# Hybrid layer on one core: decay products from GpSimd to ScalarE, the doubled residual from the mixer to the down sweeps, and the weight splits, loads and banks of the gated MLPs in another order

### What is the reference?

```python
def reference(...):                       # x: (1, 2048, 512), all float32
    h = x + mamba2(rmsnorm(x, ln1_w), ...)
    x = layernorm(x + h + (silu(h2 @ gate_w.T) * (h2 @ up_w.T)) @ down_w.T)   # h2 = rmsnorm(h, ln2_w), inner width 1792
    x = layernorm(x + (silu(x @ W_gate.T) * (x @ W_up.T)) @ W_down.T)          # inner width 1376

def mamba2(...):                          # 4 heads of 128, state 128, chunks of 128 tokens
    z, xs, Bs, Cs, dt = split(x @ w_in.T)
    xs, Bs, Cs = split(silu(causal_conv4(concat(xs, Bs, Cs)) + conv_b))
    dt = softplus(dt + dt_bias);  a = dt * -exp(A_log);  cs = cumsum(a)      # inside a chunk
    att = (C @ B.T) * where(tril, exp(cs[q] - cs[k]), 0)
    y = att @ (xh * dt) + (C @ S_prev) * exp(cs) + D * xh                     # S: the running state
    return (y * silu(z)) @ w_out.T
```

### What does the change do?

- Decay products: ScalarE makes `at_hi` and `at_lo` in place of GpSimd, one activation with a scale per partition for each head (8 per chunk). For the second chunk of a tile they stand right behind the exponentials of its first slot; for the first chunk of the next tile they stand in the second slot, behind the split of y, ahead of three evacuations and four silus of the projection, and wait for the last step of softplus.
- The doubled residual leaves the mixer, with its store and its scratch tensor. The phases of the first MLP load h1 and x, and GpSimd adds them near the end of each sweep.
- In the phases the second sweep accumulates in the other set of banks, the first unit of the next phase then takes the first sweep's; ScalarE's high parts of the weights move behind the second silu of a unit, GpSimd's low parts one unit later; layer norm's small steps are spread; loads and stores move; some tiles start at multiples of 512 bytes.

```diff
@@ -73,6 +73,7 @@
 CONV_STEPS = CONV_G * (TAPS - 1)
 H1_STEPS = 2 + 3 * NEWTON
 LN_STEPS = CPF + 8 + 3 * NEWTON
+LN_SMALL = LN_STEPS - CPF
 
 
 PAR_CONVW = 0
@@ -95,7 +96,7 @@
     first, last = [0], []
     for F in FS:
         last.append((first[-1] + F - 1) % 2)
-        first.append(last[-1])
+        first.append(1 - last[-1])
...
@@ -133,12 +134,16 @@
     return sum(sorted(set(FS), reverse=True)[:KINDS[ph] // NS]) + g - U0[ph]
 
 
+def sweep_banks(ph, s):
+    return 1 - LAST_SET[ph] if s == 0 else LAST_SET[ph]
+
+
 def step0(ph):
     return 2 * U0[ph]
 
 
 def pair_steps(ph):
-    return (2, 5, 8, 11) if FS[ph] == F_MLP else (1, 3, 5, 7)
+    return (2, 5, 8, 10) if FS[ph] == F_MLP else (1, 3, 5, 7)
 
...
 def build(nc, x, params, ln_rows, w_in, w_out, w_gu, w_dn, out):
     h1_dram = nc.dram_tensor("h1_scratch", [L, DM], F32, kind="Internal").ap()
-    xh_dram = nc.dram_tensor("xh_scratch", [L, DM], F32, kind="Internal").ap()
     x2_dram = nc.dram_tensor("x2_scratch", [L, DM], F32, kind="Internal").ap()
...
-    ring_at = place[0] = (place[0] + 63) // 64 * 64
+    ring_at = place[0] = (place[0] + 511) // 512 * 512
     slot_hi = [sb(f"slot{s}_hi", [BLOCKS, 2, P], F32R, ring_at + SLOT_BYTES * s) for s in range(SLOTS)]
     slot_lo = [sb(f"slot{s}_lo", [BLOCKS, 2, P], F32R, ring_at + SLOT_BYTES * s + SLOT_BYTES // 2)
...
@@ -294,11 +298,13 @@
     u2 = [sb(f"u2_{i}", [HALF]) for i in range(2)]
     u3 = [sb(f"u3_{i}", [HALF]) for i in range(2)]
     sg = [sb(f"sg{i}", [HALF]) for i in range(2)]
-    a_lo = [sb(f"a_lo{i}", [HALF], F32R) for i in range(STEP_BUFS)]
     assert place[0] <= mid_at, (place[0], mid_at)
     place[0] = mid_at
+    xr = [sb(f"xr{i}", [DM]) for i in range(CPF)]
     prod = [sb(f"prod{i}", [2, HALF]) for i in range(2)]
+    place[0] = (place[0] + 511) // 512 * 512
     a_hi = [sb(f"a_hi{i}", [HALF], F32R) for i in range(STEP_BUFS)]
+    a_lo = [sb(f"a_lo{i}", [HALF], F32R) for i in range(STEP_BUFS)]
...
@@ -427,8 +433,6 @@
 
                 sp.wait_ge(h1_ready, i.of(CPT, c + 1))
                 sp.dma_start(rows(h1_dram, i, T1, c), h1b[c][:]).then_inc(h1_out[c], 16)
-                sp.wait_ge(xh_ready, i.of(CPT, c + 1))
-                sp.dma_start(rows(xh_dram, i, T1, c), xres[c][:]).then_inc(xh_out[c], 16)
...
             def mixer_slot(i, c, first=False, ahead=True):
                 if ahead and c == 0:
@@ -440,7 +444,6 @@
                     store_h1(i.next(-1), c)
 
                     sp.wait_ge(h1_out[c], i.of(16))
-                    sp.wait_ge(xh_out[c], i.of(16))
                 sp.dma_start(xres[c][:], rows(x, i, T1, c)).then_inc(xres_in[c], 16)
...
@@ -510,8 +513,9 @@
                 n = 2 * ph + s
                 r = token_row(ph % NS, s, c)
                 reached(sp, y_out[c], 16 * n)
-                dram = xh_dram if normed(ph) else x2_dram
-                sp.dma_start(res[c][:], dram[r:r + P, :]).then_inc(res_in[c], 16)
+                sp.dma_start(res[c][:], source(ph)[r:r + P, :]).then_inc(res_in[c], 16)
+                if normed(ph):
+                    sp.dma_start(xr[c][:], x[r:r + P, :]).then_inc(xr_in[c], 16)
...
-                            sp.wait_ge(xh_out[c], 16 * NT1)
...
@@ -550,14 +553,11 @@
                     if f >= F - 3:
                         sp.wait_ge(gate1_full, g)
                         load_downs(ph, f - (F - 4))
-                    if ph and f == 4:
+                    store_act(g)
+                    if ph and f == F - 2:
                         for c in range(CPF):
                             store_y(ph - 1, 1, c)
-                    store_act(g)
-                    if f == 5:
-                        for c in range(CPF):
...
                     if f == F - 3:
@@ -569,13 +569,16 @@
                         if s == 0 and f == 0:
                             sp.wait_ge(gate1_full, U0[ph] + F)
                             load_downs(ph, 4)
+                        if s == 0 and f == 4:
+                            for c in range(CPF):
+                                load_res(ph, 0, c)
                         if n + RAW_BUFS < 2 * F:
                             load_act(ph, (n + RAW_BUFS) // F, (n + RAW_BUFS) % F)
                         if s == 0 and ph < NPH - 1:
                             for j in range(2):
-                                if f == pair_steps(ph)[j]:
+                                if f == pair_steps(ph)[j] + 2:
                                     load_pair(ph + 1, j + 2)
-                        if s == 1 and f == 5:
+                        if s == 1 and f == 9:
                             for c in range(CPF):
                                 store_y(ph, 0, c)
                             for c in range(CPF):
@@ -757,6 +760,8 @@
...
+                if u == 0 and ph:
+                    pe.wait_ge(res_ready, CPF * (2 * ph - 1))
                 if u == 1 and ph:
                     pe.wait_ge(res_ready, CPF * 2 * ph)
                 if u >= 2:
...
@@ -792,9 +797,12 @@
                 for c in range(CPF):
                     if f == 0 and s == 0:
                         pe.wait_ge((silu0_done, u2_ready, prod0_ready, prod1_ready)[c], U0[ph] + F - 1)
+                    elif f == 0 and ph < NPH - 1:
+                        pe.wait_ge(hf0_lo, PAIRS * (ph + 2))
+                        pe.wait_ge(hfx_lo, PAIRS * (ph + 2))
                     elif f == 0:
-                        pe.wait_ge(res_ready, CPF * 2 * ph + c + 1)
-                    psum = bank[UNIT_BANKS[1 - LAST_SET[ph]][c]]
+                        pe.wait_ge((silu0_done, u2_ready, prod0_ready, prod1_ready)[c], UNITS)
+                    psum = bank[UNIT_BANKS[sweep_banks(ph, s)][c]]
...
+            def decay_inputs(i, c, b):
+
+                act.wait_ge(dt_step, i.of(DT_STEPS, DT_STEPS))
+                reached(act, e_full, i.of(CPT, c))
+                for at, das in ((at_hi, das_hi), (at_lo, das_lo)):
+                    for h in range(H):
+                        col = c * H + h
+                        op = nc.scalar.activation(at[:, h, :], tri[:], ACT.Copy,
+                                                  scale=das[b][:, col:col + 1].bitcast(F32))
+                    op.then_inc(at_ready, 1)
+
             def load_exp_table(n):
 
                 reached(act, exp_table, n - 1)
@@ -933,14 +952,23 @@
                     elif not first:
                         y_high(i.next(-1), CPT - 1)
 
+                def split_y_and_decay():
+                    split_y()
+                    if c:
+                        decay_inputs(i.next(), 0, 1 - parity(i))
+
+                if c == 0 and not last:
+                    decay_inputs(i, 1, parity(i))
                 if last:
                     split_y()
                     square_h1(i, c)
+                    if c < CPT - 1:
+                        decay_inputs(i, c + 1, parity(i))
                     for j in (2 * c, 2 * c + 1):
                         high_of_pair(0, j)
                         high_of_sums(0, j)
                 else:
-                    projection(i.next(), c, split_y)
+                    projection(i.next(), c, split_y_and_decay)
                     if not (first or i.first == 0):
...
                 nc.scalar.activation(u2[g % 2][:], b1[:], ACT.Copy).then_inc(p1_copied, 1)
                 if ph == 0 and u < 2:
                     y_or_square(u)
-                if u and u + 2 < F:
-                    high_of_weights(g + 2)
-                if u == 0 and ph:
-                    for v in range(2):
-                        if last_down(ph - 1, v) + 5 >= FS[ph - 1]:
-                            high_of_weights(g + v)
                 if u == F - 1:
                     for n in range(2):
                         high_of_act(ph, n)
@@ -1053,7 +1075,7 @@
...
                 nc.scalar.activation(sg[g % 2][:], b1[:], ACT.Silu).then_inc(silu0_done, 1)
                 act.wait_ge(gate1_ready, g + 1)
                 nc.scalar.activation(b4[:], b4[:], ACT.Silu).then_inc(silu1_done, 1)
-                if u == 0 and ph:
+                if u + 2 < F and (u or ph):
                     high_of_weights(g + 2)
...
                     for f in range(F):
@@ -1084,7 +1106,7 @@
                     if s == 0 and f == pair_steps(ph)[j] + 1:
                         high_of_sums(ph + 1, j)
                 for v in range(2):
...
                 win_high(k)
             projection(Tile(0), 0, lambda: sum_squares(Tile(1)))
             projection(Tile(0), 1)
+            act.wait_ge(consts_ready, 5)
+            decay_inputs(Tile(0), 0, 0)
             for c in range(CPT):
...
                 high_of_norm(Tile(1), c)
             for c in range(CPT):
@@ -1379,8 +1403,11 @@
                 for c in range(CPF):
                     n = 2 * ph + s
                     dve.wait_ge(acc_full, CPF * n + c + 1)
-                    dve.wait_ge(res_in[c], 16 * (n + 1))
```

(167 more changed lines are left out.)

2 lines of the change are left out of this document (1 added, 1 removed).

### What did one profiled run look like?

How to read it: one execution, slowest core, us unless ns; L and a number is a source line. 1 busy time by engine, 2 the same in 40 slices (tenths; PEclk the granted TensorE clock), 3 DMA queues, 4 the chain that set the end, 5 groups by cost and what they waited for, 6 DMA issues and landing times.

```text
span 1166.2 us, 15422 instructions
## 1 busy us (share of the span) xinstructions
PE 1061.7 (91%) x5074; PEld 865.2 (74%) x5074; DVE 767.8 (66%) x1401; ACT 467.6 (40%) x785; POOL 671.4 (58%) x633
## 2 busy tenths in 40 slices
PE   4898898988739999989999999999999999999996
PEld 4776777777527788777878887778788778788784
DVE  6889988899764564588366555754755684765554
ACT  4555565655332333443223334523333532334320
POOL 6454655567744688562568884516886535887300
PEclk9899999989869999999999999999999999999998
DMA  4202121112210343652424446451255524244533
GB/s 181 92 28 62 39 72 63 55 58 79 71 56 37 126 144 109 217 175 99 170 80 144 145 152 203 151 183 61 100 181 196 174 92 161 86 148 157 199 105 109
DMA packets 68038, 138.83 MB, mean 119 GB/s; under 512 B 7680, under 2 KB 14080, under 8 KB 67840
## 3 DMA queue, kind: packets, MB, share of 16 engines
q1 hardware_dynamic: 67968, 137.95, 35.1%
HBM read 94.93 MB, written 42.99 MB: 118 GB/s over the span
## 4 chain that ended last, share of the span: by engine, by line
PE 59%; DVE 19%; issue 9%; POOL 6%; ACT 5%; DMA 2%; SPq 0%; DVEq 0%; ACTq 0%; POOLq 0%
PE bank L741 33%; PE bank L799 6%; PE bank L801 6%; PE bank L800 6%; DVE acc L1243 5%; POOL slot_lo L1607 3%; PE bank L599 2%; PE bank L601 2%; PE bank L600 1%; ACT slot_hi L966 1%; DVE a_lo L1374 1%; DVE y_lo_b L1280 1%; DVE xf L1343 1%; POOL hf_lo L1626 1%; DVE hf_lo L1367 1%
## 5 line engine op out<-in xcount | busy, mean ns | idle before, releaser
L1607 POOL TENSOR_TENSOR slot_lo<-slot_raw,slot_hi 128x448 fp32r<-128x448 f32 x200 | 228.3, 1174 | 127.6 <-ACT slot_hi L966 127.6
L741 PE MATMUL bank<-hf_hi,slot_hi 128*128 128x512 f32 x700 | 276.3, 395 | 18.7 <-DVE hf_lo L1367 9.7
L741 PE MATMUL bank<-hf_hi,slot_lo 128*128 128x512 f32 x700 | 274.8, 393 | 0.0
L741 PE MATMUL bank<-hf_lo,slot_hi 128*128 128x512 f32 x700 | 274.7, 392 | 0.0
L741 PEld LDWEIGHTS bank<-hf_hi,slot_hi 128*128 128x128 f32 x700 | 132.9, 190 | 50.6 <-issue 10.1
L799 PE MATMUL bank<-dn_hi,a_hi 128*128 128x512 f32 x400 | 161.0, 403 | 7.8 <-DVE a_lo L1374 4.5
L1374 DVE TENSOR_TENSOR a_lo<-araw,a_hi 128x512 fp32r<-128x512 f32 x100 | 99.8, 1008 | 89.8 <-ACT a_hi L1018 89.5
L801 PE MATMUL bank<-dn_hi,a_lo 128*128 128x512 f32 x400 | 158.8, 397 | 0.0
L800 PE MATMUL bank<-dn_lo,a_hi 128*128 128x512 f32 x400 | 158.8, 397 | 0.0
L741 PEld LDWEIGHTS bank<-hf_lo,slot_hi 128*128 128x128 f32 x700 | 133.1, 190 | 27.6
L741 PEld LDWEIGHTS bank<-hf_hi,slot_lo 128*128 128x128 f32 x700 | 132.8, 190 | 28.0
(11 more groups left out here) (160 smaller groups left out, 1839.3 us busy)
## 6 DMA issues: line engine op xcount, KB each, us to landing
act_scratch<-prod SPq DMA_DIRECT2D x50, 512.0 KB, 2.9
araw<-act_scratch SPq DMA_DIRECT2D x100, 256.0 KB, 2.9
slot_raw<-in_w_gu SPq DMA_DIRECT2D x50, 384.0 KB, 4.1
dn_raw<-in_w_dn SPq DMA_DIRECT2D x50, 256.0 KB, 4.5
a<-in_w_gu SPq DMA_DIRECT2D x50, 128.0 KB, 3.6
xin<-in_x SPq DMA_DIRECT2D x16, 256.0 KB, 3.1
xres<-in_x SPq DMA_DIRECT2D x16, 256.0 KB, 2.6
h_scratch<-h1b SPq DMA_DIRECT2D x16, 256.0 KB, 3.0
```

The costliest lines, as they stand in the source:

```text
L741: mm = nc.tensor.matmul(psum[:], w[slot][:, wb, k, :], h[:, xb, k, :], start=start and k == 0 and i == 0, stop=k == 1 and i == 2, skip_gro ...
L1607: G.tensor_tensor(lo[:, part], w[:, part], hi[:, part].bitcast(F32), ALU.subtract).then_inc(wt_lo, 1)
```

### How fast was the old version?

| | before |
|---|---|
| time, median of 3 | 1167.94 us (1165.02 to 1168.81) |
| the profiled execution | 1168.0 us, span 1166.2 us |
| PE busy | 1061.7 us (91%) |
| DVE (VectorE) busy | 767.8 us (66%) |
| POOL (GpSimd) busy | 671.4 us (58%) |
| ACT (ScalarE) busy | 467.6 us (40%) |
| DMA queues | 35.1% of 16 engines' span, 118 GB/s |

### What did the forecast say?

In the mixer no engine was taken as full; VectorE's chain, slowed by GpSimd, paces a slot. Mixer -4, passage to the MLP -8 and joins -9 sum to -21 us, giving 1147 us, range 1128 to 1164.

### Did it help?

Run time went down by 0.95%.

The changed kernel took 1155.85 us (median, 1154.41 to 1158.61) against 1167.94 us: a ratio of 0.9905, 95% interval 0.9883 to 0.9926, or 12.1 us less. Its profiled execution spans 1153.2 us.

A forecast was written before the change was run, and what follows sets the result against it.

The forecast's parts named there:

- the mixer's tiles: Mixer, eight tiles: 1.5 us per tile won in the first slot, about 1 us lost in the second, net -4 us.
- the passage between mixer and MLP: Between mixer and MLP: GpSimd's xres, at_lo and at_hi hold 9.7% of 95 us, 9 us, of which 8 were counted.
- the joins of the phases: Between phases: the other bank set saves about 9 us, an estimate of some 3 us each for three joins.
- GpSimd slowed VectorE: Mixer slots: seven taps' excess of 2.6 us should fall by some 1.5 to 2 us with three GpSimd operations gone.
- the price of that wait: Mixer's second slot: ScalarE waits for das_lo, TensorE for the evacuation until about 144 us; about 1 us per tile lost.
- The first slot: Mixer: ScalarE's eight activations, 1.8 us, delay evacuations by about 1 us, less than VectorE gives back; 1.5 us per tile won.
- The strongest rival: In every mixer tile the das_lo wait stalls projection 4 us, VectorE winning nothing: +32 us, 1183 us; chance of slower 0.07.

### Why was the prediction right in its sign and its range, and where it was wrong?

The forecast was 1147 us (1128 to 1164), 21 us less, made of 4 us from the mixer's tiles, 8 us from the passage between mixer and MLP and 9 us from the joins of the phases. Measured were 1155.85 against 1167.94 us, 12.1 us less. The range held, but two of the three terms were wrong, one by 19 us too low and one by 14 us too high; that these errors largely cancelled was luck.

**The main cause.** The four phases got 23.2 us shorter (803.6 to 780.3 us from the first unit product to the last matmul), and against that stand 9.9 us lost ahead of them. Three parts make up the 23.2 us. TensorE's idle time inside the phases fell from 19.7 to 12.0 us. Its granted clock, which fell at five places in the kernel before (0.66 to 0.97 in eight stretches of 5 us, 8.5 us lost), stays at 1.00 behind the start of the phases; 1.3 us of this is given back at the start itself, where it is low for longer. At one such place TensorE did 34 matmuls in 12 us at 0.86 before, and 46 at 1.00 in a comparable stretch after. And the down products follow one another faster: an undisturbed step of twelve took 2.72 us instead of 2.79, an estimated 7 us over 100 steps.

Of the idle time and the clock, two parts were isolated. With both down sweeps in one bank set again the phases took 6.2 us more: 4.9 us as the second sweep waits for the results of the first, and 1.4 us where the clock fell elsewhere. With the splits of the weights and layer norm's steps both in their old order they took 7.3 us more, while either alone cost nothing in the total (1155.34 and 1154.04 us against 1155.85). The other 10 us or so were undone in no run. The trace shows where they lie: the 7 us of the faster down products, and four waits of 0.81 us for `a_lo` ahead of the first down product of each phase, 3.2 us, which are gone since VectorE makes it ahead of the last unit's products. Why the down products follow faster is not shown. The change moved `a_hi`, `a_lo` and the ring of the weights to other places, starting at multiples of 512 bytes, and no run changed that alone.

**The mixer's term had the wrong sign: +14.9 us up to the last tile's step sizes, where -4 us were forecast.** Right was that GpSimd slowed VectorE: with its products and the doubled residual gone, seven convolution taps took 2.86 instead of 5.45 us, 2.6 us per slot, more than the 1.5 to 2 us of the forecast; with the products back on GpSimd and the residual still gone they took 4.42 us. Right was also that ScalarE would wait for the last step of softplus in the second slot and evacuate late; the forecast had the last projection product at about 144 us, some 3 us behind `das_lo`, and it started 3.4 us behind it, where before it had started 1.3 us ahead of it. The step that failed is the price of that wait, 1 us per tile, reasoned from TensorE having been idle until the output projection anyway. But the idle time was behind the last projection product and the new wait is ahead of it, so the product itself, the output projection, the chunk's outputs and the transposes of the next tile all moved. With the products behind the last evacuation TensorE waits 0.7 us in the second slot; ahead of it, 3.5 us, and behind that wait the granted clock was 0.82 over 8 us in one tile and 0.63 in the next, another 1.4 and 3.0 us. That is 4.2 and 5.8 us, and these two tiles took 37.9 and 39.3 us against 33.7.

Moving those eight activations behind the evacuations, same engine and same number, brought the time to 1122.63 us, with the phases unchanged (780.1 us). In the profiled executions, 29.5 us apart, the place alone cost 28.9 us ahead of the phases. With the products back on GpSimd the kernel took 1130.48 us, so moving them to ScalarE is worth 8 us when they are well placed, and costs 25 where the change put them.

That ScalarE ran its list in order is what made the wait expensive: the evacuation was ready to go, its bank full, and stood behind a product whose input was not there. The Trainium skill, PSUM — Partial Sum Buffer, section Engine vs sequencer instructions, says that the queues of ScalarE, VectorE and GpSimd are strictly first in, first out. The trace agrees: `zs` was evacuated at 186.62 us, after `das_lo` at 183.66 and eight products, though its matmuls had ended 4.6 us before.

**The first slot was judged well.** The eight products behind the exponentials made TensorE wait 1.1 us for the copied step sizes, as forecast (about 1 us), and they took 2.4 us, not 1.8: each activation of half the width took 0.29 us, not the 0.2 that half of 0.39 comes to.

**The passage to the MLP** was forecast at -8 us and came to -5.1 us. Counted were the shares of GpSimd's `xres`, `at_hi` and `at_lo` in the critical chain, 9.7% of 95 us. With the two products back on GpSimd and the residual gone the stretch was 4.1 us shorter than before; with the products on ScalarE behind the evacuations, 7.5 us. So the term was near, and the place of the products cost part of it.

**The joins were sized at less than half: -23.2 us, not -9.** The forecast priced one stretch, 940 to 960 us, with 2.6 us of idle time and 1.8 us of clock, took it for a join between two phases, gave three joins 3 us each and put them down to the bank set. But that stretch is the change of sweeps inside the third phase (TensorE waited 1.95 us for `res`, until 950.7 us), and the losses near the start of a phase were others, waits of 2.06 us for VectorE's sums in the third unit of each phase from the second on, and with one bank set again these units still took 9.5 us. Left out were also the waits for `a_lo`, the slower down products, and the fourth and fifth unit of the first phase, which took 10.8 and 11.0 us. A row that shows one place is not the price of all; the unit stages against 9.52 us per steady unit (141.2 us for 14, 110.3 us for 11) would have shown it.

**The strongest rival** was a stall of 4 us in each tile, 1183 us. The stall came (3.5 us, once per tile), but up to the last tile's step sizes it cost 14.9 us net and not 32, VectorE's relief standing against it, and the phases gave 23.2 us.

### What carries over to other kernels?

Before work is moved to an engine with free time, look at what stands behind it in that engine's order: an instruction whose input comes late must stand behind all that the critical engine waits for. Here eight activations of 0.29 us per tile made the kernel 25 us slower than GpSimd's products in one place and 8 us faster in the other. When a wait is priced against idle time that was there already, check that both lie at the same point of the critical engine's order; idle time behind the new wait doesn't absorb it. And where undoing one part shows nothing, undo the parts that meet on the same engine together before calling them free. Compare stretches without a wait as well: the 7 us of the down products stand in no list of waits.

### What was not expected of the hardware?

- The clock's price. In the changed kernel a wait of 3.5 us was followed by 8 us at a granted clock of 0.69; later waits of 1.69 and 2.07 us left it at 1.00. With the splits and layer norm's steps both in their old order two waits of the same length, 2.07 us from 611.5 us and 2.06 us from 831.7 us, ended differently. Its stretches:

```profile
607.80:619.80 12.00, 9.58 (x41) 7.30 (x40) 9.26 (x18) 4.36 (x6) 10.11 (x12) 1.00 0.28 87
```

```profile
828.00:840.00 12.00, 9.60 (x34) 7.13 (x33) 8.47 (x16) 4.08 (x6) 10.11 (x12) 0.86 0.29 89
```

  Behind the first the clock stayed at 1.00; behind the second it fell to a mean of 0.86, and 34 matmuls were done in 12 us where it had been 41. The length of one wait doesn't tell whether the clock falls.
- VectorE's steps on 8 or fewer columns took 0.16 us with GpSimd idle and up to 1.2 us while it worked, so a busy GpSimd stretches the small steps too and not only the wide ones: the first step of `rstd`, 2 columns, took 1.22 us in the kernel before and after, beside GpSimd's `ysum`.
